# One attention stage in place of three, and two weight pieces of the MLP stage loaded earlier

## The edit

`q_phase`, `cross_phase` and `self_phase` become one stage, `attention_phase`, with one set of semaphores, one PSUM tensor of eight banks and SBUF buffers at fixed offsets. The first query projection stands ahead of the context stage's prologue; the other three are put between the four chunks of that prologue. While the last batch of the context attention is scored, the weights of self attention are loaded and split, and the first tiles of self attention are begun; its pipeline is entered at its third step. In `mlp_phase` the first two of the 11 weight pieces of each macro tile are loaded at the end of the macro tile before, ahead of the wait for its outputs.

The diff, cut (outside the MLP stage only added and unchanged lines are shown, as the code they replace stands above; the steps of self attention are otherwise those of before):

```diff
+def q_stage(nc, sc, bank, x, wq, bq, q_all, id_t, raw):
     scale = float(DH) ** -0.5
+    NM = B // MT
+    x_t = sc.at("q_x", [P, MT, D], F32, 65)
+    y_t = sc.at("q_y", [P, MT, D], F32, 73)
+    yT = [sc.at(f"q_yT{k}", [P, DC, MT * S], F32R, kb) for k, kb in enumerate((85, 179))]
+    w = [sc.at(f"q_w{k}", [P, DC, D], F32R, 187 + 8 * k) for k in range(2)]
+    q_out = sc.at("q_out", [P, 2, MT, S], F32, 81)
...
+    def load_x(sp, m):
+        await_count(sp, y_ready, m * MT)
+        for j in range(MT):
+            sp.dma_start(x_t[:, j], x_v[m][:, j]).then_inc(x_loaded[j], 16)
+    def load_weights(sp):
+        sp.dma_start(raw[:], wq).then_inc(w_loaded, 16)
+        sp.dma_start(b_t[:], bq).then_inc(b_loaded, 16)
+    def store(sp, m):
+        for g in range(DC):
+            sp.wait_ge(q_ready, START + m * DC + (g + 1))
+            sp.dma_start(q_v[m][g], q_out[:, g % 2]).then_inc(stored[g % 2], 16)
...
+    def normalise(dve, m):
+        await_count(dve, rstd_ready, m)
+        for j in range(MT):
+            dve.wait_ge(x_loaded[j], START + m * 16 + 16)
+            norm_stats(dve, x_t[:, j], st[:, j], 1e-5, chain, START + m * MT * NORM_LINKS + j * NORM_LINKS, var_ready)
+        dve.wait_ge(rstd_ready, START + m + 1)
+        await_count(dve, turned, m * MT)
+        for j in range(MT):
+            dve.tensor_scalar(y_t[:, j], x_t[:, j], st[:, j, 8:9], rstd[:, j:j + 1],
+                              ALU.subtract, ALU.mult).then_inc(y_ready, 1)
+    def weights_lo(dve):
+        for c in range(DC):
+            dve.wait_ge(w_hi, START + c + 1)
+            dve.tensor_tensor(w[1][:, c], raw[:, c], w[0][:, c].bitcast(F32), ALU.subtract).then_inc(w_ready, 1)
+    def turned_lo(dve, m):
+        for j in range(MT):
+            dve.wait_ge(yT_hi, START + m * MT + (j + 1))
+            hi = yT[0][:, :, j * S:(j + 1) * S]
+            dve.tensor_tensor(yT[1][:, :, j * S:(j + 1) * S], tr[:, j].rearrange("p (c s) -> p c s", c=DC),
+                              hi.bitcast(F32), ALU.subtract).then_inc(yT_ready, 1)
+    def turn(pe, m):
+        for j in range(MT):
+            pe.wait_ge(y_ready, START + m * MT + (j + 1))
             for c in range(DC):
+                t = pe.transpose(tr[:, j, c * P:(c + 1) * P], y_t[:, j, c * P:(c + 1) * P], id_t[:])
+            t.then_inc(turned, 1)
+    def project(pe, m):
+        pe.wait_ge(yT_ready, START + m * MT + MT)
+        pe.wait_ge(w_ready, START + DC)
+        for g in range(DC):
+            await_count(pe, q_ready, m * DC + g - 1)
             for c in range(DC):
+                mm = split_matmul(pe, pr[:, g % 2], [k[:, c, g * P:(g + 1) * P] for k in w],
+                                  [k[:, c] for k in yT], c == 0, c == DC - 1)
+            mm.then_inc(projected, 1)
...
+def pipeline(nc, eng, step, depth, first=0):
+    for k in range(first, UNROLL):
+        step(Tile(0, k))
...
+def self_stage(nc, sc, banks, att, x, wo, bo, ln1, w_qkv, wo2, ln2, resid, y2, id_t, ones):
+    eps_k = 0.001
+    weights = (wo, *w_qkv, wo2)
+    w_t = [[sc.at(f"s_w{n}_{k}", [P, DC, D], F32R, kb + 8 * k) for k in range(2)]
+           for n, kb in enumerate((107, 123, 155, 171, 33))]
+    w_raw = sc.at("s_w_raw", [P, 2, DC, D], F32, 139)
...
+    bank = [banks[:, k] for k in (0, 7, 6, 2, 3, 4, 5, 1)]
...
+    def load_weights(sp, n):
+        await_count(sp, w_ready, n - 1)
+        sp.dma_start(w_raw[:, n % 2], weights[n]).then_inc(wload[n % 2], 16)
+    def load_first_rows(sp):
+        for name, src in (("bo", bo), ("s1", ln1[0]), ("b1", ln1[1])):
+            sp.dma_start(rows[name][:], src.to_broadcast([P, D])).then_inc(rows_loaded, 16)
+    def load_last_rows(sp):
+        for name, src in (("s2", ln2[0]), ("b2", ln2[1])):
+            sp.dma_start(rows[name][:], src.to_broadcast([P, D])).then_inc(rows_loaded, 16)
+    def load_tile(sp, s):
+        await_count(sp, attT_lo, s.count(plus=-1))
+        sp.dma_start(att_t[:, s.ring(2)], att_v[s.n][s.k]).then_inc(att_loaded[s.ring(2)], 16)
+        await_count(sp, xbo_ready, s.count(plus=-1))
+        sp.dma_start(x_t[:, s.ring(2)], x_v[s.n][s.k]).then_inc(x_loaded[s.ring(2)], 16)
...
+    def scalar(act):
+        def step(s):
+            if s.exists():
+                input_hi(act, s)
+            act_step(act, s)
+        act_step(act, Tile(0, 1))
+        weights_hi(act, 4)
+        pipeline(nc, act, step, 3, first=2)
...
+    def vector(dve):
+        def step(s):
+            if s.exists():
+                input_lo(dve, s)
+            dve_step(dve, s)
+        dve_step(dve, Tile(0, 1))
+        weights_lo(dve, 4)
+        pipeline(nc, dve, step, 3, first=2)
...
+        pe.wait_ge(x1_ready, START + 1)
+        input_product(pe, Tile(0, 1))
+        turn_input(pe, Tile(0, 0))
+        queries(pe, Tile(0, 0))
+        keys_values(pe, Tile(0, 0))
+        turn_features(pe, Tile(0, 0))
+        pipeline(nc, pe, step, 3, first=2)
...
+def attention_phase(nc, x, wq, bq, ctx, wk, bk, wv, bv, ident, wo, bo, ln1, w_qkv, wo2, ln2,
+                    q_all, attT, resid, y2):
     NS = NKC * DC
     ADDS = NS - DC
+    LAST = B - 1
...
+        bank = sc.ps("bank", [P, 8, KC])
+        scores, proj = bank[:, 0:HG], bank[:, 6:8]
+        acc, den = (bank[:, n].rearrange("p (g s) -> p g s", g=DC) for n in (4, 5))
...
+        q = q_stage(nc, sc, bank, x, wq, bq, q_all, id_t, raw[2])
+        late = self_stage(nc, sc, bank, attT, x, wo, bo, ln1, w_qkv, wo2, ln2, resid, y2, id_t, ones)
+        FIRST, SECOND = Tile(0, 0), Tile(0, 1)
...
+            q.load_x(sp, 0)
+            q.load_weights(sp)
+            sp.dma_start(id_t[:], ident).then_inc(id_loaded, 16)
             load_ctx(0, 0)
+            q.load_x(sp, 1)
+            for m in range(B // MT):
+                q.store(sp, m)
+                if m == 0:
+                    q.await_stored(sp, 0)
+                    load_q_max(0)
+                    load_q(0)
+                if m + 2 < B // MT:
+                    q.load_x(sp, m + 2)
+                if m + 1 < NKC:
+                    load_ctx(0, m + 1)
             load_ctx(1, 0)
+            q.await_stored(sp, B // MT - 1)
             with looped(nc, sp, 0, B - 2) as i:
                 macro(i)
             macro(B - 2, ahead=False)
+            sp.wait_ge(v_done, START + B * KT)
+            sp.wait_ge(stored, START + 16 * LAST)
+            late.load_weights(sp, 0)
+            late.load_tile(sp, FIRST)
+            late.load_first_rows(sp)
+            late.load_weights(sp, 1)
+            late.load_tile(sp, SECOND)
+            late.load_weights(sp, 2)
+            late.load_weights(sp, 3)
+            store(LAST)
+            late.load_last_rows(sp)
+            late.load_weights(sp, 4)
             sp.wait_ge(stored, START + 16 * B)
+            late.sync(sp)
...
+            q.set_half(pool)
             pool.memset(one[:], 1.0).then_inc(set_up, 1)
             pool.memset(ones[:], 1.0).then_inc(set_up, 1)
             pool.memset(shift_in[:], 0.0).then_inc(set_up, 1)
+            late.constants(pool)
             pool.wait_ge(set_up, START + 3)
             for c in range(NKC):
+                q.inverse_root(pool, c)
                 split_ctx(0, c)
             split_ctx(1, 0)
+            pool.wait_ge(loaded, START + 32)
+            q.await_stored(pool, B // MT - 1)
             with looped(nc, pool, 0, B - 2) as i:
                 macro(i)
             macro(B - 2, ahead=False)
+            pool.wait_ge(late.rows_loaded, START + 48)
+            pool.wait_ge(scored, START + B * NS)
+            late.pool_step(pool, FIRST)
+            add_bias(LAST)
+            pool.wait_ge(late.rows_loaded, START + 80)
+            late.gpsimd(pool)
...
+            act.dma_start(raw[0][:], wk).then_inc(wk_loaded, 16)
+            act.dma_start(raw[1][:], wv).then_inc(wv_loaded, 16)
             act.dma_start(bk_t[:], bk).then_inc(loaded, 16)
             act.dma_start(bv_t[:], bv).then_inc(loaded, 16)
+            q.weights_hi(act)
+            q.turned_hi(act, 0)
+            for n, (sem, w) in enumerate(((wk_loaded, wk_t), (wv_loaded, wv_t))):
+                act.wait_ge(sem, START + 16)
+                act.activation(w[0][:], raw[n][:], ACT.Copy).then_inc(w_hi, 1)
+            act.wait_ge(loaded, START + 32)
+            q.scaled_out(act, 0)
             for c in range(NKC):
                 for g in range(DC):
                     item(0, "k", c, g)
+                if c:
+                    q.scaled_out(act, c)
                 for v in range(TPC if c < NKC - 1 else TPC - 1):
                     item(0, "v", c, v)
+                if c < NKC - 1:
+                    q.turned_hi(act, c + 1)
+            with looped(nc, act, 0, LAST) as i:
                 macro(i)
+            copy_shift(LAST)
+            item(LAST, "v", NKC - 1, TPC - 1)
+            for s in range(NS):
+                exp(LAST, s)
+                if s in (2, 4, 6, 8):
+                    late.weights_hi(act, s // 2 - 1)
```

(113 more changed lines are left out.)

941 lines of the change are left out of this document (385 added, 556 removed).

## What the kernel has to compute

```python
def xattn(q, k, v, wq, bq, wk, bk, wv, bv, wo, bo):
    qh = (q @ wq + bq).reshape(b, -1, NH, D).transpose(0, 2, 1, 3)
    kh = (k @ wk + bk).reshape(b, -1, NH, D).transpose(0, 2, 1, 3)
    vh = (v @ wv + bv).reshape(b, -1, NH, D).transpose(0, 2, 1, 3)
    score = softmax(einsum('bhqd,bhkd->bhqk', qh, kh) / SCALE, axis=-1)
    out = einsum('bhqk,bhkd->bhqd', score, vh)
    return out.transpose(0, 2, 1, 3).reshape(b, -1, NH * D) @ wo + bo

def attn(inputs, ...):
    x = layer_norm(inputs, ln1_scale, ln1_bias)
    q, k, v = (einsum('bsd,dhm->bshm', x, w) for w in (wq, wk, wv))
    attn = performer_causal_attention(q, k, v)     # phi = relu + 0.001
    x = einsum('bshm,hmd->bsd', attn, wo) + inputs
    y = layer_norm(x, ln2_scale, ln2_bias)
    return x + gelu(y @ w1 + b1) @ w2 + b2

x = x + xattn(layernorm(x), ctx, ctx, ...)
x = x + attn(layernorm(x), ...)
x = x + ffn(layernorm(x), w_gate, w_up, w_down)    # FP4 rounding
```

## Baseline

| | before |
|---|---|
| median of three runs | 3845.05 us (3843.35 to 3849.64) |
| the profiled execution, its own time | 3844.87 us |
| its span in the profile | 3843.1 us |
| TensorE busy | 3597.2 us (94%) |
| VectorE busy | 1698.0 us (44%) |
| ScalarE busy | 1100.5 us (29%) |
| GpSimd busy | 2014.5 us (52%) |
| mean granted clock of TensorE | 0.972 |

### One profiled run, no edit

The page is one execution under the profiler, slowest core; times in us unless marked ns, Lnnn a source line. Parts: engine busy times, 40 slices in busy tenths (PEclk is TensorE's granted clock), DMA queues, the critical chain, the costliest instruction groups (busy, mean ns, idle before and its releaser), DMA issues. The chain is left out here.

```text
span 3843.1 us, 75662 instructions
## 1 busy us (share of the span) xinstructions
PE 3597.2 (94%) x31956; PEld 2671.5 (70%) x31956; DVE 1698.0 (44%) x2489; ACT 1100.5 (29%) x1249; POOL 2014.5 (52%) x1157
## 2 busy tenths in 40 slices
PE   6899999999999999999999999939995899959999
PEld 5566776777777767767777777637774677748887
DVE  4323222222222232231222223357884866658997
ACT  2133333333333333333333333331111322221111
POOL 0366876867667667758667676413442400013332
PEclk9899999999999999999999999979997999979999
DMA  3110110100110101101001101020112322230000
GB/s 127 55 37 24 41 39 18 51 32 26 40 43 23 42 32 34 42 15 51 32 26 47 36 26 40 7 95 31 52 49 77 115 78 78 68 113 17 22 22 17
DMA packets 83944, 174.85 MB, mean 45 GB/s; under 512 B 7248, under 2 KB 43728, under 8 KB 74448
## 3 DMA queue, kind: packets, MB, share of 16 engines
q1 hardware_dynamic: 83088, 169.38, 13.1%
q10 hardware_dynamic: 576, 1.12, 0.1%
HBM read 136.66 MB, written 33.82 MB: 44 GB/s over the span
## 5 line engine op out<-in xcount | busy, mean ns | idle before, releaser
L460 DVE TENSOR_REDUCE x_maxima<-x_scores 128x4 f32<-128x2048 f32 x256 | 586.7, 2292 | 1707.8 <-PE x_scores L543 1707.8
L66 PE MATMUL x_proj<-x_ctx,x_wk 128*128 128x512 f32 x3072 | 770.3, 400 | 31.0 <-DVE x_pick L498 31.0
L66 PE MATMUL x_proj<-x_wv,x_ctx 128*128 128x512 f32 x3072 | 775.2, 400 | 0.0
L66 PEld LDWEIGHTS x_proj<-x_wv,x_ctx 128*128 128x128 f32 x3072 | 556.8, 188 | 247.5 <-issue 91.1
L66 PEld LDWEIGHTS x_proj<-x_ctx,x_wk 128*128 128x128 f32 x3072 | 559.4, 188 | 238.5 <-issue 94.5
L308 POOL TENSOR_TENSOR x_pairs<-x_probsT 128x1024 f32<-128x1024 f32 x240 | 570.9, 2379 | 265.6 <-ACT x_probsT L419 259.2
L419 ACT ACTIVATE x_probsT<-x_scores 128x2048 f32<-128x2048 f32 x256 | 481.7, 1882 | 211.7 <-PE x_scores L557 161.3
L409 ACT ACTIVATE x_k<-x_proj,x_bk 128x512 f32<-128x512 f32 x256 | 175.9, 687 | 637.1 <-PE x_proj L66 637.1
L413 ACT ACTIVATE x_v<-x_proj 128x512 f32<-128x512 f32 x256 | 153.0, 598 | 698.7 <-PE x_proj L66 698.7
L371 POOL TENSOR_TENSOR x_ctx<-x_ctx_raw,x_ctx 128x2048 fp32r<-128x2048 f32 x64 | 294.9, 4608 | 5.0
L543 PE MATMUL x_scores<-x_k,x_q_max 32*128 32x512 f32 x2048 | 291.9, 640 | 2.4 <-DVE x_maxima L460 2.4
(11 more groups left out here) (195 smaller groups left out, 3893.7 us busy)
## 6 DMA issues: line engine op xcount, KB each, us to landing
x_ctx_raw<-in_ctx SPq DMA_DIRECT2D x64, 1024.0 KB, 5.0
m_ff_src<-in_w_ff SPq DMA_DIRECT2D x44, 192.0 KB, 2.5
wq_ff<-m_ff_dst SPq DMA_DIRECT2D x44, 192.0 KB, 1.9
m_w_raw<-in_w SPq DMA_DIRECT2D x32, 256.0 KB, 3.1
q_x<-in_x SPq DMA_DIRECT2D x16, 256.0 KB, 3.4
q_all<-q_q_out SPq DMA_DIRECT2D x16, 256.0 KB, 2.3
x_q_max<-q_all SPq DMA_DIRECT2D x16, 256.0 KB, 6.5
x_q<-q_all SPq DMA_DIRECT2D x16, 256.0 KB, 2.7
```

Source lines behind the costliest of these rows:

```text
L66: mm = pe.matmul(out, lhs[a], rhs[b], start=first and n == 0, stop=last and n == 2)
L460: dve.tensor_reduce(maxima[:, c, cols(g, HG)], scores[:], AX.X, ALU.max).then_inc(maxed, 1)
```

## A guess before measuring

The prediction took TensorE, busy 94% of the span, as the bound, so only its idle time could pay. Gains of 12, 34 and 20 us made 66 us: 3779 us, range 3757 to 3802.

## On the chip

New time over old: 0.9831, so faster.

The changed kernel takes 3781.66 us (median of four, 3773.66 to 3785.87) against 3845.55 us: ratio 0.9831, 95% interval 0.9818 to 0.9845. A second set of four executions of the same changed kernel gave 3774.35 us (3772.66 to 3777.41), ratio 0.9817 (0.9801 to 0.9833), and a repeat of the kernel before gave 0.9998 (0.9989 to 1.0008). The change saves 64 to 72 us, and differences of under about 8 us between two kernels are not told by their times here; for those the traces are read. Two executions of the changed kernel were profiled, one in each set. Figures headed "after" are from the first (span 3775.7 us); where the second (span 3771.0 us) differs, it is named.

What follows compares the result with a forecast made beforehand.

Steps and rivals of the forecast that it cites:

- the first border: Query stage to context stage: the loop of batches starts at 213 us against 225, 12 us gained.
- the second border: Context's last denominators to self attention's first query product: 59 us fall to about 20, less 5 for splits; gain 34 us.
- the MLP stage: Later MLP macro tiles: with both weight pieces there ahead, three TensorE gaps go, gaining 20 us.
- That only TensorE's idle time counts: Whole kernel: TensorE is busy 94%, so gains come only at two stage borders and MLP macro tile starts.
- the 17 us reckoned: Context prologue: three other query projections, with turns and a wait for row maxima, cost about 17 us each.
- reckoned: 16: Kernel start: made dearer by 9 us for raising semaphores and 7 us for competing first transfers.
- the 9 us estimated: Kernel start: GpSimd raises over 100 semaphores, not about 20, before the first load, 9 us more.
- Transfers that compete: Kernel start: query and context weights compete for the first transfers, 7 us more.
- the term of 5 us: Last context batch: weight splits stretch its scores, taking 5 us off the gain at the second border.
- The other side: Start-up transfers and interleaved projections stall TensorE 10 us more per chunk, ScalarE splits cost the second border's gain: about 3855 us.

## Afterwards

### Why the prediction was right, and where its terms were off

**The outcome.** The prediction was 3779 us, 66 us less than before, made of 12 us at the first border, 34 us at the second and 20 us in the MLP stage. Measured were 3781.7 and 3774.4 us in two sets of executions. The main cause is that TensorE, busy for 94% of the span, no longer stands idle at the two borders inside the new stage. With the merged stage alone the kernel took 3791.4 us against 3843.8 us (ratio 0.9865), which is 52 us; with only the first two weight pieces of each MLP macro tile loaded earlier it took 3832.1 us (ratio 0.9970), which is 12 us. They add up to 64 us.

**That only TensorE's idle time counts.** Right, but for 3 us. The loop of batches, 2250 us long with TensorE busy throughout, did not become shorter (2252 us). The gains lie at places where TensorE had waited: 31 us for the context's weights, 59 us from the last denominators to the first query product, 5.2 to 6.0 us in three macro tiles. Some 3 us more come from the last stage, whose code is the same; why is not shown.

**The first border, 12 us.** Measured 16.0 us in one profiled execution, the loop starting at 208.8 us and not at 224.8, and 23.8 us in another of the same kernel, at 201.0 us. The parts were these. The 31.0 us of idle ahead of the first context product are gone. The three other query projections with their turns cost 15.6 us each between the chunks, not the 17 us reckoned. Against that the first projection starts 19.7 us later in the one execution and 11.9 us in the other (reckoned: 16).

Of this delay, raising 111 semaphores, not 20, before the first load moved that load from 2.62 to 10.12 us: 7.5 us for 91 more, 0.08 us each, against the 9 us estimated. GpSimd's first operation of the stage waits for just that, 9.60 us after the change, and 2.10 us before it:

```profile
2.62 0.10 POOL L148 MEMSET q_half<- 128x4 f32 x1 [2.10 <-POOLq L50]
```

Transfers that compete, for which the prediction took 7 us, fit 4.4 us: VectorE begins its statistics on the first x tile 5.3 to 5.5 us after that tile's load was issued, not 2.7 us, and waits 1.5 to 1.6 us for the second. No run has these loads without the others, so this part is read and not shown.

The step that failed is a term the prediction did not have: VectorE and GpSimd hold each other up. In the first execution this cost 7.6 us. One normalising operation took 3.85 us where the others took 0.54, and one weight split 5.0 us where the others took 0.68, each ending 0.3 to 0.6 us behind an operation of GpSimd. In the second execution they were normal, and GpSimd's operation took 6.05 us in place of 3.60. With GpSimd's work held back they were normal too, with the same transfers in flight, and the projection started at 31.05 us in place of 38.68. The Trainium skill, "SBUF — State Buffer", section "Who interferes with whom", says that VectorE, in certain operations, and GpSimd need the same pair of ports, that whichever issues first holds it for a whole instruction while the other blocks, and that transfers do not contend with engines; this case's traces agree on both, with 3.85 us for 0.54 on the one side, 6.05 us for 3.60 on the other, and 0.54 us again while transfers landed.

**The interleaving.** The prediction put down the gain to work behind work, without saying how much the order between the chunks gives. With all queries ahead of the context prologue, and the stores in good order, the loop started at 212.4 us, against 201.0 us in the execution of the changed kernel whose first projection started as early (30.9 us; 30.7 us there). Each further projection cost 19.3 us, not 15.6. The interleaving is worth 3 x 3.7 = 11 us.

**The second border, 34 us.** The net is right: 34.5 us are left at the last output projection of self attention (48.5 us ahead of before, less the 14.0 us that the last batch already had at its start). To the third tile's input product 40.2 us were gained; 3.3 us went into the last batch of scores, where the prediction took 5 us off for the splits, and 2.4 us were given back in the pipeline. (In the second profiled execution the net, taken to the MLP's first turn, is 32 us.) The mechanism was half told. The prediction spoke of weights and the first tile being ready. With that overlap undone, and the stage still one, the way from the last denominators to the first query product was 40.9 us, not 58.9 and not 12.4: 18 us belong to the border itself (the last store, the barrier, the 56 semaphores raised ahead of the first weight load), and 28 us to the overlap. The splits behind the last batch made it longer, 64.2 us against 58.1 us without them, so the term of 5 us was well sized; taken over the last batch and the first tiles of self attention the overlap is worth 14 to 16 us, and the kernel without it took 3794.6 us, 13 to 20 us more.

**The MLP stage, 20 us.** Right in kind, too large. The prediction let three waits and the slow matmuls behind them vanish; its own figures, 5.8 to 6.0 us and some 2 us for each, make 23 to 24 us and not 20. 1.8 to 1.9 us of each wait stayed: VectorE still rounds the first piece before it splits the second hidden tile, and does so while GpSimd adds a bias, so that three of its operations took 1.5 to 1.75 us in place of 0.56 to 0.68. The three waits fell from 17.0 us together to 5.5 us, and the stage from 423.8 to 407.8 us (410.8 us in the second profiled execution). With the pieces alone the time fell by 11.7 us and the stage by 13.5. The term should have been 5.7 less 1.9 us for each of three tiles, and one to two microseconds of slower matmuls.

**Why the sum held.** 16 to 24 for 12, 32 to 34 for 34, 12 to 16 for 20: the errors of the first and the last term cancel, and that is luck. Only the second was sized well, and part of that by luck too, as the border's 18 us were not reckoned by themselves.

**The other side.** The feared stalls of 10 us in each of the four prologue chunks did not come: TensorE waits 2.4 us ahead of each turn. An order can cost as much: with all queries ahead, an x load ahead of the query stores and a split of GpSimd among them cost 13 us.

### What to carry to other kernels

When an engine is busy 94% of the time and two stages meet, read the stretch from its last product of one to its first of the next, and split it into the border (last store, barrier, semaphores, first load) and the loads and preparation behind it; the first part goes by merging, the second only by overlap. Where preparation for the next stage is moved under work, look at what the preparing engines do to each other, and at what stands ahead in the queue of transfers: those two took 7.6 us in one execution of the changed kernel and 13 us in a badly ordered one. Profile such a kernel more than once before mending a wait: the 7.6 us came and went between two executions of the same code. A wait that an earlier load removes need not be gone altogether: subtract what the engine must still do between the load and the product, 1.9 us here.

### What the runs showed of the hardware

- An operation of VectorE on SBUF can wait for a whole operation of GpSimd: single operations of 0.54 and 0.68 us took 3.85 and 5.0 us, and one of 2.27 us took 5.74 us, beside operations of GpSimd of 3.6 to 6.6 us. Which of the two is hurt can turn, even between two executions of the same kernel: in the one GpSimd's operation of 3.60 us took 6.05 us and VectorE's kept their lengths. With VectorE's long split running, another of GpSimd took 6.55 us and not 4.58. In the MLP stage VectorE's operations of 0.56 us took 1.53 us beside GpSimd's.
- 91 more semaphores raised by GpSimd ahead of the first transfer cost 7.5 us, 0.08 us each. Before, the same work stood at the stage borders, also in TensorE's idle time.
- After TensorE's idle time at the second border the mean granted clock of the stretch from 2541 to 2621 us was 0.64 before; in the changed kernel it was 0.73 from 2526 to 2571 us. Twelve matmuls took 3.0 us at full clock and 4.6 to 5.5 us there, so an idle stretch costs more than its length.
